# The tokenizer stage: all patches loaded at once as 96 stacked rows of high and low parts, single-pass first layer and residual, high parts of the units on ScalarE

**Profile.** One profiled execution on the slowest core, in us unless ns is written; L12 is line 12 of the kernel. 1 busy time (PEld: TensorE's weight loads), 2 busy tenths in 40 slices (PEclk: granted clock), 3 DMA queues, 4 the chain that ended last, 5 costly groups with the idle time before them and its releaser, 6 DMA issues.

```text
span 2948.7 us, 49571 instructions
## 1 busy us (share of the span) xinstructions
PE 2699.2 (92%) x16052; PEld 2342.5 (79%) x16054; DVE 1880.3 (64%) x4826; ACT 1060.5 (36%) x1987; POOL 447.6 (15%) x432
## 2 busy tenths in 40 slices
PE   7779989987764999999799999999999999999998
PEld 6768888886544889888677788888888888888887
DVE  5546666655316767777578866767567576666755
ACT  1157766771222434443233322222222222222222
POOL 1222222303453222222000100101001010000100
PEclk9889999996787999999799999999999999999999
DMA  4188888862666656666300000000000000000000
GB/s 119 32 240 255 241 247 242 238 214 69 204 175 162 143 138 154 149 139 153 82 27 1 29 0 0 28 0 28 0 0 28 0 28 0 0 28 0 7 21 28
DMA packets 169929, 269.22 MB, mean 91 GB/s; under 512 B 15394, under 2 KB 131205, under 8 KB 168401
## 3 DMA queue, kind: packets, MB, share of 16 engines
q1 hardware_dynamic: 162641, 259.23, 32.2%
q0 software_dynamic: 7168, 8.51, 0.9%
HBM read 139.36 MB, written 107.36 MB: 84 GB/s over the span
## 4 chain that ended last, share of the span: by engine, by line
PE 45%; DVE 3%; issue 1%; ACT 1%; DVEq 0%; ACTq 0%
PE gm_down L2058 16%; PE gm_up L2066 11%; PE gm_up_pair L2066 9%; PE gm_down L2059 8%; DVE gm_hh L65 1%; DVE gm_hl L69 0%; PE gm_up_pair L2040 0%; DVE gm_xl L69 0%; ACT gm_xh L1967 0%; PE gm_up_pair L2030 0%; ACT gm_hh L1982 0%; ACT gm_hid L2006 0%; PE gm_up_pair L2046 0%; DVE gm_mass L1776 0%; DVE gm_mass L1775 0%
## 5 line engine op out<-in xcount | busy, mean ns | idle before, releaser
L2058 PE MATMUL gm_down<-gm_w,gm_hh 128*125 128x512 f32 x2048 | 722.8, 395 | 4.5 <-DVE gm_hl L69 4.5
L2059 PE MATMUL gm_down<-gm_w,gm_hl 128*125 128x256 f32 x2048 | 575.2, 281 | 0.0
L2058 PEld LDWEIGHTS gm_down<-gm_w,gm_hh 128*125 128x125 f32 x2048 | 379.3, 185 | 102.6 <-DVE gm_hl L69 8.5
L2006 ACT ACTIVATE gm_hid<-gm_up,gm_b 128x500 f32<-128x500 f32 x224 | 152.1, 679 | 692.5 <-PE gm_up L2066 687.1
L2059 PEld LDWEIGHTS gm_down<-gm_w,gm_hl 128*125 128x125 f32 x2048 | 380.6, 186 | 2.8
L69 DVE TENSOR_TENSOR gm_hl<-gm_hid,gm_hh 128x500 fp32r<-128x500 f32 x512 | 347.7, 679 | 32.0 <-ACT gm_hh L1982 14.6
L1905 DVE SCALAR_TENSOR_TENSOR H<-gm_down,gm_gate,H 125x256 f32 (+1 forms) x256 | 120.1, 481 | 328.0 <-PE gm_down L2059 328.0
L65 DVE CAST gm_hh<-gm_hid 128x500 fp32r<-128x500 f32 x480 | 224.7, 468 | 97.3 <-ACT gm_hid L2006 80.2
L1580 ACT ACTIVATE fe_phi<-fe_phi_ps 128x500 f32<-128x500 f32 x256 | 149.8, 586 | 286.8 <-PE fe_phi_ps L1634 286.7
L2066 PE MATMUL gm_up<-gm_xh,gm_w1h 128*128 (+1 forms) x576 | 227.6, 395 | 3.2 <-POOL gm_w1l L69 2.6
L2066 PE MATMUL gm_up<-gm_xl,gm_w1h 128*128 (+1 forms) x576 | 225.1, 391 | 0.0
(11 more groups left out here) (310 smaller groups left out, 5682.9 us busy)
## 6 DMA issues: line engine op xcount, KB each, us to landing
rel_t<-at_ts SPq DMA_DIRECT2D x16, 2048.0 KB, 12.2
fe_stk<-z_pieces SPq DMA_DIRECT2D x16, 2048.0 KB
at_bias<-rel_t SPq DMA_DIRECT2D x16, 2000.0 KB, 9.0
rel_t<-at_ts SPq DMA_DIRECT2D x16, 1024.0 KB, 9.9
at_bias<-rel_t SPq DMA_DIRECT2D x16, 1024.0 KB, 6.4
gm_raw<-in_gm_w SPq DMA_DIRECT2D x16, 1024.0 KB, 5.3
rt_wt<-in_rt_w SPq DMA_DIRECT2D x64, 194.0 KB, 2.9
at_qs<-at_qp SPq DMA_DIRECT2D x96, 128.0 KB, 8.1
```

The lines of the kernel that those rows point to most:

```text
L2006: nc.scalar.activation(hid[f % 2][:, :], up[f % 4][:, 0:CHUNK], ACT.Relu, bias=b1[:, ds(e, 1), f:f + 1].rearrange("p a f -> p (a f)")).the ...
L2058: nc.tensor.matmul(down[t][0:ROWS, :], hh[:, f, rows], w2[:, f, :, :].rearrange("p a d -> p (a d)"), start=(f == 0), stop=False)
L2059: last = nc.tensor.matmul(down[t][0:ROWS, 0:D], hl[:, f, rows], w2h[:, f, :], start=False, stop=(f == FT - 1))
```

**Old kernel.**

| | before |
|---|---|
| median of three runs | 2949.81 us |
| profiled execution | 2950.47 us, span 2948.7 us, mean granted TensorE clock 0.952 |
| busy share of the span | PE 92%, DVE 64%, ACT 36%, POOL 15% |
| first matmul of the tokenizer | 8.09 us after the start |
| second layer of sequence 0, first matmul | 19.03 us |
| loads of the patches of sequences 2 and 3 issued | from 22.84 us |
| last row statistics of the tokenizer | end at 115.6 us |
| SiLU of 128x500 on ScalarE | 587 ns; a table load of ScalarE takes 1.28 us |
| VectorE, 128x500: cast to the high part, low part | 417 ns and 679 ns from 90 to 105 us |
| VectorE, fill of 128x768 | 0.70 us |

**Reference program.**

```python
def _L0_tok_ref(x, W_h, b_h, W_o, b_o, W_r, b_r):    # x: (16, 4000), patches of 16
    xp = x.reshape(B, -1, P)
    mp = mask.reshape(B, -1, P)                      # all ones here
    x_cat = jnp.concatenate([xp, mp], axis=-1)       # 32 features per token
    hid = jax.nn.silu(jnp.einsum('bnf,if->bni', x_cat, W_h) + b_h)   # 512 units
    out = jnp.einsum('bni,hi->bnh', hid, W_o) + b_o
    res = jnp.einsum('bnf,hf->bnh', x_cat, W_r) + b_r
    return out + res
...
h = _L0_tok_ref(x, ...)
h = h + _L0_attn_ref(_layernorm(h, axis=-1), ...)
...
```

**Modification.** The host lays out 96 rows of first-layer weights: rows 0 to 31 and 32 to 63 hold the 32 weight rows (16 of data, 16 of the mask) twice, rows 64 to 79 the data rows once more, rows 80 to 95 the biases, and two more columns say which rows become low parts. The patches of all 16 sequences are loaded in three copies beside rows of ones; ScalarE makes the high parts of all 96 rows and VectorE overwrites the last data copy by low parts, 500 tokens at a time. VectorE turns the weights into high and low rows. One `float32r` product over 96 rows then gives high times high, high times low and low times high at once. The high parts of the units move from VectorE to ScalarE, the loops are unrolled, and the SP queue loads no patches later; it waits at the end of the stage for the fills.

```diff
+XROWS = 3 * 2 * PATCH
...
             def _(sp):
+                sp.dma_start(wraw[0:XROWS, :], io["tok_in"]).then_inc(w_loaded, 16)
                 sp.wait_ge(cleared, 1)
-                sp.dma_start(win[0:XCAT, :], io["tok_in"][:, :]).then_inc(w_loaded, 16)
-                sp.dma_start(wout[:, :, :], io["tok_out"].rearrange("(k p) d -> p k d", p=P)).then_inc(w_loaded, 16)
-                sp.wait_ge(cleared, 5)
-                def load(it, s):
-                    n = it * 2 + s
-                    since(sp, x_used, n - 1)
-                    sp.dma_start(xcat[s][0:PATCH, :], io["xt"][:, ds(n * S, S)]).then_inc(x_loaded[s], 16)
-                load(0, 0)
-                load(0, 1)
+                for g in range(3):
+                    sp.dma_start(xraw[2 * g * PATCH:(2 * g + 1) * PATCH, :], io["xt"]).then_inc(x_loaded, 16)
+                sp.dma_start(wout[:, :, :], io["tok_out"].rearrange("(k p) d -> p k d", p=P)).then_inc(o_loaded, 16)
                 preload(sp)
-                with sp.Fori(1, B // 2) as it:
-                    load(it, 0)
-                    load(it, 1)
+                sp.wait_ge(padded, 16 * (2 + E0 // 8))
...
             def _(dve):
+                v.memset(xraw[rows, :], 1.0).then_inc(cleared, 1)
+                dve.wait_ge(w_loaded, 16)
+                split_high(v, whigh[rows, :], wraw[rows, 0:HID + D]).then_inc(in_split, 1)
...
+                v.scalar_tensor_tensor(win[rows, :], wlow[rows, :], wraw[rows, HID + D + 1:HID + D + 2], wside[rows, :], ALU.mult, ALU.add).then_inc(in_split, 1)
+                def low_x(c):
+                    dve.wait_ge(x_high, c + 1)
+                    tok = slice(c * 2 * S, (c + 1) * 2 * S)
+                    split_low(v, xcat[low_rows, tok], xraw[low_rows, tok], xcat[low_rows, tok]).then_inc(x_low, 1)
+                low_x(0)
+                dve.wait_ge(o_loaded, 16)
...
                 def parts(n, s):
+                    if n % 2 == 0 and n + 2 < B:
+                        low_x(n // 2 + 1)
                     for half in range(2):
-                        split_high(nc.vector, hh[s][:, f, :], hid[s][:, f, :]).then_inc(halved, 1)
-                        dve.wait_ge(halved, k + 1)
+                        dve.wait_ge(halved, n * 2 + half + 1)
                         since(dve, out_mm, n - 1)
+                        split_low(v, hl[s][:, f, :], hid[s][:, f, :], hh[s][:, f, :]).then_inc(split, 1)
...
             def _(act):
+                def high_x(c):
+                    tok = slice(c * 2 * S, (c + 1) * 2 * S)
+                    nc.scalar.activation(xcat[0:XROWS, tok], xraw[0:XROWS, tok], ACT.Copy).then_inc(x_high, 1)
...
+                    since(act, out_mm, n - 1)
+                    for half in range(2):
+                        f = slice(2 * half, 2 * half + 2)
+                        act.wait_ge(hid_act, n * 2 + half + 1)
+                        nc.scalar.activation(hh[s][:, f, :], hid[s][:, f, :], ACT.Copy).then_inc(halved, 1)
...
             def _(pe):
-                            last = nc.tensor.matmul(hid_ps[s][:, half, k * S:(k + 1) * S], win[:, f * P:(f + 1) * P], xcat[s][:, :], start=True, stop=True)
+                            last = nc.tensor.matmul(hid_ps[s][:, half, k * S:(k + 1) * S], win[0:XROWS, f * P:(f + 1) * P], xcat[0:XROWS, n * S:(n + 1) * S], start=True, stop=True)
...
-                        last = nc.tensor.matmul(out_ps[s][0:ROWS, t, 0:D], xcat[s][:, t * ROWS:(t + 1) * ROWS], win[:, HID:HID + D], start=True, stop=False)
+                        nc.tensor.matmul(out_ps[s][0:ROWS, t, 0:D], xcat[0:XROWS, n * S + t * ROWS:n * S + (t + 1) * ROWS], win[0:XROWS, HID:HID + D], start=True, stop=False)
```

More of the change, by code:

```diff
@@ L156, in sequences, with stage_tokens @@
         body(it, 1)
-def stage_tokens(nc, io, H, mv, preload, preclear):
+XROWS = 3 * 2 * PATCH
+def stage_tokens(nc, io, H, mv, preload, preclear, padded):
     with Stage(nc, "tok") as st:
-        win = st.sb("win", [P, HID + D])
+        wraw = st.sb("wraw", [P, HID + D + 2])
+        whigh, wlow, wside = st.sb("whigh", [P, HID + D], R32), st.sb("wlow", [P, HID + D]), st.sb("wside", [P, HID + D])
+        win = st.sb("win", [P, HID + D], R32)
         wout = st.sb("wout", [P, NHID, D])
-        xcat = [st.sb(f"xcat{s}", [P, S]) for s in range(2)]
+        xraw, xcat = st.sb("xraw", [P, B * S]), st.sb("xcat", [P, B * S], R32)
         wouth, woutl = st.sb("wouth", [P, NHID, D], R32), st.sb("woutl", [P, NHID, D], R32)
@@ L173, in stage_tokens, with one_ahead @@
         out_ps = [st.ps(f"out_ps{s}", [P, 2, 512]) for s in range(2)]
-        w_loaded, cleared = st.sem("w_loaded"), st.sem("cleared")
-        x_loaded = [st.sem(f"x_loaded{s}") for s in range(2)]
+        w_loaded, o_loaded, x_loaded, cleared = (st.sem(n) for n in ("w_loaded", "o_loaded", "x_loaded", "cleared"))
+        x_high, x_low = st.sem("x_high"), st.sem("x_low")
         hid_mm, hid_act, out_mm = st.sem("hid_mm"), st.sem("hid_act"), st.sem("out_mm")
-        h_done, w_split, halved, split = (st.sem(n) for n in ("h_done", "w_split", "halved", "split"))
-        x_used = st.sem("x_used")
-        def one_ahead(eng, ahead, behind):
+        h_done, w_split, in_split, halved, split = (st.sem(n) for n in ("h_done", "w_split", "in_split", "halved", "split"))
+        low_rows = slice(2 * PATCH, 3 * PATCH)
+        def one_ahead(ahead, behind):
             ahead(0, 0)
[L183 to L190, removed]
+            for n in range(1, B):
+                ahead(n, n % 2)
+                behind(n - 1, 1 - n % 2)
+            behind(B - 1, (B - 1) % 2)
         with nc.Block() as block:
@@ L218, in _ @@
             def _(dve):
[L219 to L223, removed]
+                v, rows = nc.vector, slice(0, XROWS)
+                v.memset(xraw[rows, :], 1.0).then_inc(cleared, 1)
+                dve.wait_ge(w_loaded, 16)
@@ new lines, in _ @@
+                split_high(v, whigh[rows, :], wraw[rows, 0:HID + D]).then_inc(in_split, 1)
+                dve.wait_ge(in_split, 1)
+                split_low(v, wlow[rows, :], wraw[rows, 0:HID + D], whigh[rows, :]).then_inc(in_split, 1)
+                v.tensor_scalar(wside[rows, :], whigh[rows, :].bitcast(F32), wraw[rows, HID + D:HID + D + 1], None, ALU.mult).then_inc(in_split, 1)
+                dve.wait_ge(in_split, 3)
+                v.scalar_tensor_tensor(win[rows, :], wlow[rows, :], wraw[rows, HID + D + 1:HID + D + 2], wside[rows, :], ALU.mult, ALU.add).then_inc(in_split, 1)
@@ new lines, in low_x @@
+                def low_x(c):
[4 more added lines that the diff above has]
+                dve.wait_ge(o_loaded, 16)
+                split_high(v, wouth[:, :, :], wout[:, :, :]).then_inc(w_split, 1)
+                dve.wait_ge(w_split, 1)
+                split_low(v, woutl[:, :, :], wout[:, :, :], wouth[:, :, :]).then_inc(w_split, 1)
@@ L225, in parts @@
                 def parts(n, s):
+                    if n % 2 == 0 and n + 2 < B:
+                        low_x(n // 2 + 1)
                     for half in range(2):
-                        k, f = n * 2 + half, slice(2 * half, 2 * half + 2)
-                        dve.wait_ge(hid_act, k + 1)
+                        f = slice(2 * half, 2 * half + 2)
+                        dve.wait_ge(halved, n * 2 + half + 1)
                         since(dve, out_mm, n - 1)
-                        split_high(nc.vector, hh[s][:, f, :], hid[s][:, f, :]).then_inc(halved, 1)
@@ L240, in take @@
                 def take(n, s):
                     dve.wait_ge(out_mm, n + 1)
-                    nc.vector.tensor_copy(H[0:ROWS, ds(n * 2, 2), :], out_ps[s][0:ROWS, :, 0:D]).then_inc(h_done, 1)
+                    v.tensor_copy(H[0:ROWS, 2 * n:2 * n + 2, :], out_ps[s][0:ROWS, :, 0:D]).then_inc(h_done, 1)
                     stats.take(dve, n, h_done, n + 1)
-                one_ahead(dve, parts, take)
+                one_ahead(parts, take)
             @block.scalar
             def _(act):
-                def silu(it, s):
-                    n = it * 2 + s
+                def high_x(c):
+                    tok = slice(c * 2 * S, (c + 1) * 2 * S)
+                    nc.scalar.activation(xcat[0:XROWS, tok], xraw[0:XROWS, tok], ACT.Copy).then_inc(x_high, 1)
@@ L251, in silu @@
+                act.wait_ge(cleared, 1)
+                act.wait_ge(x_loaded, 16 * 3)
+                high_x(0)
+                for n in range(B):
+                    s = n % 2
+                    if n % 2 == 0 and n + 2 < B:
+                        high_x(n // 2 + 1)
                     for half in range(2):
+                        f = slice(2 * half, 2 * half + 2)
                         act.wait_ge(hid_mm, n * 2 + half + 1)
                         since(act, split, (n - 1) * 2)
-                        nc.scalar.activation(hid[s][:, 2 * half:2 * half + 2, :], hid_ps[s][:, half, 0:2 * S].rearrange("p (a t) -> p a t", a=2), ACT.Silu).then_inc(hid_act, 1)
@@ L256, in _ @@
```

(29 more changed lines are left out.)

**Estimate beforehand.** The prediction took TensorE to bound the first stage, on the path to the end, and VectorE after the change. Its terms, -15 - 9 + 4 + 1 = -19 us, led from 2949.8 to about 2930 us, range 2917 to 2942.

**After the run.** Change in run time: -0.81%.

The changed kernel took 2929.18 us (median of four runs, 2925.83 to 2931.17) against 2953.2 us (2945.68 to 2958.48) for the kernel before, measured with it: a ratio of 0.9919, 95% interval 0.9893 to 0.9946. That is 24 us less, with 16 to 32 us inside the interval. The profiled execution has a span of 2924.0 us and a mean granted clock of 0.956.

The account below looks back on a forecast made before the run.

Parts of the forecast that it names:

- The stage lies on the path to the end, and TensorE bounds it: First stage of the kernel: its gain reaches the end in full; TensorE is the steady limit, 5.38 us per sequence.
- VectorE becomes the limit, 4.25 us per sequence: Steady sequences of the first stage: TensorE would need 3.8 us, so VectorE's 1.36 + 2.53 + 0.34 us sets the pace.
- Two casts moved to ScalarE keep VectorE out of the way: Steady sequences: VectorE loses two casts of 0.41 us per sequence; ScalarE, with half a seventh pass, stays under 3 us.
- The stall behind the large fills goes, 9 us: From 25 to 35 us, loads of sequences 2 and 3 wait behind large fills; loading patches first saves about 9 us.
- A start 4 us later, and 1 us lost beside GpSimd: Stage start: fill, larger loads and splits delay the first matmul perhaps 4 us; slow VectorE beside GpSimd's weight split costs 1 us.
- The way to the other side, table changes at each sequence: ScalarE changes Silu and Copy tables twice per sequence, over 5.5 us each; kernel ends near 2955 us; chance of slower 0.05.
- the other terms (-9 + 4 + 1): Forecast outside the steady pace: 9 us saved by the removed stall, 4 us later start, 1 us lost beside GpSimd.
- the 15: Steady part of the first stage: fifteen sequences, each about 1.0 us shorter, save about 15 us.

**Why the time came out as predicted, and which steps did not.**

The main cause: TensorE set the pace of the tokenizer, and the change takes passes from it, as the first layer and the residual are multiplied in one pass and no longer as fp32. A sequence took 5.38 us before and 4.16 us after; over the 13 steps from sequence 1 to 14 that is 15.9 us of the 20.9 us by which the tokenizer's end (the first VectorE operation of the next stage) came earlier. With the first layer and residual of the changed kernel put back to two-pass fp32 and all else kept, a sequence took 5.39 us, the tokenizer ended 18.0 us later, and the kernel took 2950.72 us, 0.9991 of before (0.9975 to 1.0006): nearly the whole gain was gone.

- *The stage lies on the path to the end, and TensorE bounds it: right.* It ended 20.9 us earlier, and the kernel took 24 us less (16 to 32). Of the 24.7 us between the two profiled spans, the other 3.8 do not come from this stage; one later stretch of the same code alone took 2015.3 and 2011.6 us.
- *VectorE becomes the limit, 4.25 us per sequence: wrong in the engine, near in the size by luck.* The pace was 4.16 us, but TensorE set it, with a wait that the prediction did not have: each residual waited for VectorE's copy, which empties the accumulator that the last second layer has just filled, and the profile shows TensorE idle for 0.3 to 0.4 us there. When the residual was moved behind the next first layer, the wait went and a sequence took 3.76 us. VectorE then had no idle time before its copies, so its own sum is about 3.8 us, not 4.25. The prediction took 2.53 us for the run from the copy to the moments out of a trace in which it held more waits; after the change it is 2.30 us (56.26 to 58.56 us), and the two low parts take 1.27 us, not 1.36. With 0.34 us for the patches that is 3.91 us, and in the trace operations overlap by about 0.1 us, as a copy starts at 60.48 us while the low parts before it last from 59.30 to 60.57 us. Had VectorE really needed 4.25 us, it would not have stood idle for 0.63 us before every second copy.
- *Two casts moved to ScalarE keep VectorE out of the way: right.* With them back on VectorE a sequence took 4.65 us, the tokenizer ended 9.2 us later and the kernel took 2941.3 us. ScalarE was busy 17.37 of 30 us from 45 to 75 us. The two gains are not a sum: either one undone, another engine sets the pace.
- *The stall behind the large fills goes, 9 us: right, too small.* From sequence 0 to 1 it took 17.2 us before and 4.1 after; 1.2 us of the difference is the faster pace, so the stall was worth 11.8 us. The early loads alone, in the kernel before, brought this step from 17.2 to 5.4 us, the tokenizer's end 8.6 us forward and the time to 0.9974 of before (0.9963 to 0.9984).
- *A start 4 us later, and 1 us lost beside GpSimd: too small.* The copy of sequence 0 came 7.9 us later, all of it there at the first matmul (16.58 against 8.09 us). The loads were issued 2.1 us later, behind the larger fill; they took 3.7 us longer to land (8.8 us against 5.1); and a table load and the two splits stood between landing and first matmul, 2.8 us. With the first quarter of the patches loaded ahead, the first matmul came at 10.86 us, so 5.7 of the 8.5 us hung on the size of the loads, the term that was mis-sized most. VectorE did slow down beside GpSimd's weight split, but as much in the kernel before: there a 128x500 subtraction took 2.24 us in place of 0.68 and a cast 4.72 us in place of 0.42, and in the changed kernel a 16x500 subtraction took 2.38 us in place of 0.67. The Trainium skill, on the page GPSIMD Engine Reference, section Specifications, says that GpSimd shares its interfaces to SBUF, the on-chip memory, with VectorE, with contention for VectorE instructions that read two SBUF inputs or run in a 2-port performance mode; the trace agrees for the subtractions, which read two. The cast reads one and was slow too; in which mode it ran, no run here shows.
- *The way to the other side, table changes at each sequence: did not come.* ScalarE loaded two tables (1.28 us each) at the start, one for Copy and one for SiLU, and none after them in this stage. The first lay openly on the way to the first matmul, at 13.82 us. The price of this way did not follow from its terms either: four and a half passes of 0.6 us and two loads of 1.28 us are 5.3 us, not over 5.5, and even at 5.5 us a sequence the other terms (-9 + 4 + 1) lead to about 2948 us, not 2955.

That 2929.18 us lies within 1 us of the 2930 us forecast is in part luck, as the errors of the terms partly cancelled. The start cost 2.9 us more than the 5 us forecast, the stall gave 2.8 us more than the 9, and the pace about 2 us more than the 15, as a step became 1.22 us shorter and not 1.0 (its own terms, 5.38 - 4.25, would have given 1.1). Together the tokenizer ended 20.9 us earlier where 19 us were forecast, and the kernel before, measured again beside the changed one, took 2953.2 us and not the 2949.8 us from which the forecast counted.

**What to carry to other kernels.**

Work out the pace of a pipelined loop for each engine alone, and then look for the accumulator or buffer that one engine must empty before another may go on: here TensorE's wait for that copy, 0.3 to 0.4 us of idle time in 4.16 us, set the pace, and moving two matmuls behind other work brought it to 3.76 us, where VectorE was the limit. Where two resources lie close, as 5.38 us by TensorE with its fp32 passes and 4.65 us by VectorE with the casts here, relieving one alone gives only the distance to the other. A load made ahead of everything delays the start by the time that the whole of it takes to land, so split off what the first step needs: here that brought the first matmul from 16.58 to 10.86 us.

**What the runs showed that was not expected.**

- The early loads with products over 34 rows, in place of 128 with unneeded rows multiplied along, left TensorE busy all the time between 45 and 115 us, but its granted clock was 0.86 there, a mean of stretches at its two levels of 1.2 and 2.4 GHz (0.50 from 86 to 88 us, 1.00 from 89 to 92 us), and a sequence took 5.77 us, or 7.30 us where the clock fell. With all 128 rows the clock was 1.00 and a sequence took 5.38 us. The 96 rows of the changed kernel ran at 1.00 too. The smaller products were no faster even at a clock of 1.00: first layer and residual took 2.75 us over 34 rows (64.85 to 67.60 us) and 2.36 us over 128. The two runs differ in the rows, in the fills that go with them and in the order of the first loads; what in this moves the clock was not tried further.
- A first layer and residual of six products took 2.36 us as fp32 and 0.72 us in one pass (62.15 to 62.87 us, with the wait removed), over three times less, though the trace shows only two matmul records for each fp32 product. The first was measured over 128 rows, the second over 96.
- With the first quarter of the patches loaded ahead, the slow operations beside GpSimd fell on other sequences, and half of the time won was lost there: 10.0 us at sequence 0, 4.8 us at the tokenizer's end.
